# TensorE's warm-up as five products of 384 columns in place of fifteen of 128, in a graph network on eight cores

### Which function is being tuned?

```python
def block0(x, adj):                       # x: (8, 1024, 128), adj: (1024, 1024) of 0 and 1
    h = x @ others_weight
    u1, u2 = h @ a1, h @ a2               # the two halves of att_weight
    e = u1[:, idx1] + u2[:, idx2]         # (8, 1024, 1024)
    e = where(e >= 0, e, 0.1 * e)
    att = softmax(where(adj > 0, e, -9e15), axis=1)
    return att @ h + x @ self_weight

def block1(h, adj):
    for _ in range(5):
        m = adj @ h                       # in_matrix and out_matrix are both adj
        av = concatenate([m, m], -1)
        u3 = h @ u3_w.T + u3_b
        z = sigmoid(av @ w3_w.T + w3_b + u3)
        r = sigmoid(av @ w4_w.T + w4_b + u3)
        hv = tanh(av @ w5_w.T + w5_b + (r * h @ u5_w.T + u5_b))
        h = (1 - z) * h + z * hv
    return h

x = layernorm(x + block0(x, adj))
return layernorm(x + block1(x, adj))
```

### What does the change do?

A constant WARM of 384 is new. The tile `ones` becomes 384 columns wide in place of 128, filled by the same single memset. A warm-up product has the first 128 columns of `ones` as weights and all 384 as the moving operand, and writes 384 columns of bank 7. The six products ahead of the product with `natt` become two, the nine behind it three. TensorE waits for the first constant before it begins, as before. Nothing else differs.

```diff
--- before.py
+++ after.py
@@ -31,6 +31,7 @@
 
 AHEAD = 3
 PITCH = N + 16
+WARM = 3 * P
 
 
 def build_program(nc):
@@ -71,7 +72,7 @@
         gate_in = sb("gate_in", [P, 8, D])
         gate_sum = sb("gate_sum", [P, 3, D])
         bias_in = sb("bias_in", [P, 5])
-        ones = sb("ones", [P, P])
+        ones = sb("ones", [P, WARM])
         ws1 = sb("ws1", [P, D])
         minus_ones = sb("minus_ones", [P, P])
         natt = sb("natt", [P, 2 + P])
@@ -929,13 +930,13 @@
 
                 def warm_up(times, place=bank[7]):
                     for _ in range(times):
-                        pe.matmul(place[:, 0:P], ones[:], ones[:], start=True, stop=True)
-
-                warm_up(6)
+                        pe.matmul(place[:, 0:WARM], ones[:, 0:P], ones[:], start=True, stop=True)
+
+                warm_up(2)
 
                 pe.wait_ge(natt_ready, 1)
                 pe.matmul(nwa_psum, head_in[:, WOT:WOT + D], natt[:], start=True, stop=True).then_inc(nwa_in_psum, 1)
-                warm_up(9)
+                warm_up(3)
                 pe.wait_ge(x_loaded, 16)
```

### What does the profiler show before the change?

One profiled execution on the slowest core, in us unless ns is written; L12 is line 12 of the kernel. 1 busy time (PEld: TensorE's weight loads), 2 busy tenths in 40 slices (PEclk: granted clock), 3 DMA queues, 4 the chain that ended last, 5 costly groups with the idle time before them and its releaser, 6 DMA issues.

```text
span 116.3 us, 1729 instructions; the slowest of 8 cores (113.9 to 116.3 us)
## 1 busy us (share of the span) xinstructions
PE 108.2 (93%) x546; PEld 87.0 (75%) x546; DVE 69.5 (60%) x219; ACT 65.8 (57%) x143; POOL 52.4 (45%) x79
## 2 busy tenths in 40 slices
PE   6989998889999999999999999999999999999910
PEld 6969787779777887887877878778878778785800
DVE  0203698599993379722887525786247972245990
ACT  4007989583875887423777226783138752354980
POOL 3012559568874640980216910429404099727000
PEclk9999999999999999999999999999999999999997
DMA  2899999992000000000000000000000000000004
GB/s 27 111 313 307 311 306 359 405 386 80 0 3 6 0 0 0 0 0 0 0 0 3 6 0 0 0 0 0 0 0 0 6 0 0 0 0 0 0 12 168
DMA packets 3464, 8.16 MB, mean 70 GB/s; under 512 B 512, under 2 KB 1024, under 8 KB 3456
## 3 DMA queue, kind: packets, MB, share of 16 engines
q1 hardware_dynamic: 3312, 7.93, 22.0%
q10 hardware_dynamic: 144, 0.13, 0.3%
HBM read 5.44 MB, written 0.52 MB: 51 GB/s over the span
## 4 chain that ended last, share of the span: by engine, by line
PE 72%; DVE 3%; issue 2%; ACT 2%; POOL 1%; DVEq 0%; POOLq 0%
PE bank L1050 32%; PE bank L1063 6%; PE bank L1059 6%; PE bank L1060 6%; PE bank L1120 4%; PE bank L983 2%; PE bank L1071 2%; PE bank L1069 2%; PE bank L1078 2%; PE bank L1108 2%; PE bank L1104 2%; PE bank L1103 2%; ACT adj_in L569 2%; PE bank L1113 1%; PE bank L1003 1%
## 5 line engine op out<-in xcount | busy, mean ns | idle before, releaser
L1050 PE MATMUL bank<-adjT,hN_hi 128*128 128x512 f32 x80 | 23.8, 396 | 0.0
L1050 PE MATMUL bank<-adjT,hN_lo 128*128 128x512 f32 x80 | 22.8, 398 | 0.0
L393 POOL TENSOR_TENSOR adj_in<-adj_in,hT 128x512 f32<-128x512 f32 x6 | 7.8, 1294 | 27.0 <-ACT adj_in L523 27.0
L1050 PEld LDWEIGHTS bank<-adjT,hN_hi 128*128 128x128 f32 x80 | 14.8, 188 | 3.4 <-issue 0.4
L1050 PEld LDWEIGHTS bank<-adjT,hN_lo 128*128 128x128 f32 x80 | 14.6, 188 | 3.1
L792 DVE TENSOR_TENSOR m_lo<-bank,m_hi 128x512 fp32r<-128x512 f32 x10 | 6.9, 689 | 11.8 <-ACT m_hi L509 11.8
L509 ACT ACTIVATE m_hi<-bank 128x512 fp32r<-128x512 f32 x10 | 6.0, 599 | 13.1 <-PE bank L1050 13.1
L1059 PE MATMUL bank<-m_hi,gate_hi 128*128 128x512 f32 x29 | 12.6, 433 | 0.0
L1063 PE MATMUL bank<-m_lo,gate_hi 128*128 128x512 f32 x29 | 11.6, 400 | 0.0
L1060 PE MATMUL bank<-m_hi,gate_lo 128*128 128x512 f32 x29 | 11.4, 394 | 0.0
L388 POOL TENSOR_TENSOR hT_lo<-hT,hT_hi 128x512 fp32r<-128x512 f32 x8 | 10.3, 1291 | 0.7
(11 more groups left out here) (142 smaller groups left out, 226.3 us busy)
## 6 DMA issues: line engine op xcount, KB each, us to landing
adj_in<-adj_turned SPq DMA_DIRECT2D x8, 512.0 KB, 11.4
adjT<-adj_in SPq DMA_DIRECT2D x8, 256.0 KB, 9.1
xT<-x_turned SPq DMA_DIRECT2D x1, 512.0 KB, 6.3
gate_in<-gate_w SPq DMA_DIRECT2D x1, 512.0 KB, 9.3
out<-adj_in SPq DMA_DIRECT2D x1, 256.0 KB, 2.3
head_in<-head SPq DMA_DIRECT2D x1, 128.0 KB, 6.3
out<-adj_in SPq DMA_DIRECT2D x1, 128.0 KB, 1.8
out<-adj_in ACTq DMA_DIRECT2D x1, 128.0 KB, 2.2
```

The source lines that it names most:

```text
L393: pool.tensor_tensor(rest[u], rest[u], before(n)[u][:], ALU.mult).then_inc(rest_ready[u], 1)
L1050: i = pe.matmul(bM[o][:], part[k][:, q, :], adjT[:, k * HT + q, cols(o)], start=(first and part is parts[0] and q == 0), stop=(last and pa ...
```

### How long did it take before?

| | before |
|---|---|
| time, median of 3 runs | 118.23 us (117.98 to 128.04) |
| time of the profiled execution | 118.09 us |
| its span, slowest core (all cores) | 116.3 us (113.9 to 116.3) |
| granted TensorE clock, mean of a core | 0.985 to 0.997 |
| PE busy | 108.2 us (93%), 546 matmul passes |
| DVE, ACT, POOL busy | 69.5, 65.8, 52.4 us |
| the warm-up's line (L932) | 5.9 us busy, 30 passes for 15 products |
| share of the chain that ended last | PE 72%, of it the adjacency products (L1050) 32% |

### What did the forecast say?

The prediction took the warm-up as bound by its columns and the stage behind it by waits for the adjacency matrix. It added 0.0 to 0.3 us of delay to 118.23 us, giving 118.3 us, range 117.6 to 119.1.

### What happened to the run time?

Run time stayed within half a per cent, down by 0.45%.

| | before | after |
|---|---|---|
| time, median of 22 runs each, in turn | 117.99 us (117.14 to 128.04) | 117.33 us (116.81 to 120.64) |
| ratio to before | | 0.9955, 95% interval 0.9933 to 0.9976 |
| time of the profiled execution | 118.09 us | 117.17 us |
| spans of the eight cores | 113.9 to 116.3 us | 114.7 to 115.4 us |

The changed kernel is a little faster, by 0.45% in this comparison, clear of 1 with its interval. The forecast was 118.3 us, within 117.6 to 119.1: a small delay or none. The measured 117.33 us lies under that range.

A forecast was written before the change was run, and what follows sets the result against it.

The forecast's parts named there:

- the same work for the array: Warm-up on TensorE: both versions 1,920 columns, two passes each, bound by columns; fewer instructions take nothing off.
- The mean of 0.16 us a pass: Second warm-up batch before the change: eighteen passes from 4.15 to 7.17 us, the array changing to its faster level inside.
- the memset: Start of the kernel: tile ones three times as wide, about 0.28 us more, TensorE starting at about 1.28 instead of 1.00.
- the delay is absorbed: Waits for x until 7.55 us and for the adjacency matrix, 6.1 us on GpSimd, absorb most of the later start.
- that allowance: End of the kernel: 0.0 to 0.3 us of the warm-up's delay counted on 118.23 us.
- that fewer instructions do nothing: Warm-up on TensorE: small products bound by columns, not number, so fewer instructions take nothing off the batch.
- the limit of the stage: Stage behind the first real product: waits for the adjacency matrix, 6.1 us in six waits of GpSimd alone.
- the 118.23 of the first three: Whole kernel before the change: 118.23 us, the time on which the forecast counted its delay.
- the delay that was added in the forecast: Whole kernel: 0.0 to 0.3 us from the later warm-up start, counted on 118.23 for 118.3 us.
- the clock rival: Faster clock only behind first real products: half speed from 7.55 to about 14 us, 121.2 us; slower by over 2%: 0.04.

The follow-up runs named there:

- the three with the early fetch: Kernel before, unchanged, run again: 1.0014; 384-wide tile with fifteen products of 128 columns: 1.0039; changed kernel with 40 idle instructions: 1.0011.
- the coarse products alone: Against the kernel before: five products of 384 columns reading the 128-column tile three times over, tile and memset unchanged; ratio 0.9989 (0.9953 to 1.0025).

### Why was the prediction wrong, and where it was right?

**The main cause, as far as it is settled.** The change removes 40 instructions of TensorE, and with them a disturbance of the load of the adjacency matrix. In the kernel before, a block of TensorE's instructions (16 KB) is fetched through one of the DMA engines at 18.9 to 20.7 us, while the last tile of the matrix comes in. On two of eight cores it went ahead of packets of that tile. On the slowest core the fetch ended at 21.35 us, the last two 4 KB packets followed it, and their share landed at 22.54 us, 1.45 us behind the other fifteen. That core ended at 116.3 us, the others at 113.9 to 115.8. After the change the same fetch starts at 21.9 to 25.6 us, when the tile has landed, and the slowest core ends at 115.4 us.

**Why the landing sets the end.** In nine profiles of eight cores each, with different warm-ups, the end of a core comes 93.7 to 94.6 us after ScalarE starts on the eighth tile, 0.02 to 0.78 us behind its landing. Over the 72 cores the span follows that start (correlation 0.91) and not the start of the first product of x, which moved between 6.4 and 8.5 us (correlation -0.02).

**What shows it.** With 40 idle instructions added to the changed kernel the fetch returned to 18.9 to 20.5 us and the ratio to the kernel before was 1.0011 (0.9987 to 1.0036), against 0.9955 (0.9933 to 0.9976) without them, so the gain was gone although shape and tile were those of the change. With 48 KB more on one DMA engine ahead of the last tile its last share landed 1.40 us later and the kernel took 118.13 us in place of 117.05. The ratios of the four kernels with the late fetch were 0.9955, 0.9984, 0.9989 and, with 16 KB of data added, 0.9991; those of the three with the early fetch 1.0014, 1.0039 and 1.0011. On 4 of the 32 profiled cores with the early fetch the last share came over 1.2 us behind the rest, each time on the fetch's engine; on none of 32 with the late one, where the largest delay was 1.12 us. The executions whose spans are on record agree: in 78 with the early fetch the slowest core's span is on average 0.69 us over the median of its eight cores, in 49 with the late fetch 0.53 us.

**What stays open.** The size. Only the first comparison, 0.9955, stands clear of 1; the changed kernel measured again in a later job gave 0.9984 (0.9956 to 1.0013), and the coarse products alone 0.9989 (0.9953 to 1.0025). The interval of the kernel with the idle instructions sets it apart from 0.9955, but hardly from these two. The difference of the two spreads, 0.16 us, is 0.14% of the time. So the gain is put at 0.1 to 0.5%, and chance may hold a part of the first figure. Nor is a fetch always harmful: on 27 of the 32 cores with the early one the packet behind it was not the last tile's. And 16 KB of added data on one engine, ahead of the last tile, changed nothing (117.07 us against 117.05): the share behind them became the last of the tile on seven of the eight cores, and all had landed by 20.91 us, where 21.30 was the latest without them.

**Right: the same work for the array.** The prediction held that fifteen products of 128 columns are bound by their columns, as five of 384 are. The warm-up products ahead of the product with natt took 2.72 us before and 2.71 after (3.92 less 1.21), and the instructions saved took nothing off the warm-up. The mean of 0.16 us a pass that it read in the second batch (3.02 over 18 is 0.17) blends two paces: passes start 0.21 us apart up to the rise of the clock at 5.9 us and 0.11 us apart behind it.

**Nearly right: the memset.** The wider memset of `ones` was put at 0.28 us of later start; it was 0.21 us (1.00 to 1.21).

**Right in the changed kernel: the delay is absorbed.** Most of the later start was to vanish in the waits for the matrix, with up to 0.3 us left. With the idle instructions the first product of x came at 7.7 to 8.5 us, later than in the changed kernel (6.5 to 7.8), and the kernel was as fast as before. The wide tile with the fifteen small products is a doubt: its ratio of 1.0039 (1.0008 to 1.0070) is 0.5 us, above that allowance, with 0.1 to 0.8 us inside the interval. What made it slower is not shown.

**Wrong: that fewer instructions do nothing.** This is the step that failed. The prediction counted instructions only as time on TensorE and put their removal at nothing, with only a delay of 0.0 to 0.3 us in its sum. It treated the adjacency load, which it named as the limit of the stage, as a fixed thing that swallows delays, and didn't ask what else goes through the DMA engines then. In place of nothing, the removal moved the instruction fetch out of that load, which is worth 0.1 to 0.5%, in the first comparison 0.45%. The page before lists four packets of queue 8 as "instruction", and their place in time was to be had from the view of the DMA queues with a window. The late last tile was in the trace too: GpSimd waits 1.27 us for it on the slowest core and not at all on the fastest.

**Wrong: the level and the range.** The forecast was 118.3 us, 117.6 to 119.1. The median of the kernel before was 117.99 us over 22 runs in place of the 118.23 of the first three. Of the 0.97 us between 118.3 and 117.33, 0.24 is that; of the rest, 0.66 is the fall of the median and 0.07 the delay that was added in the forecast. A range whose lower end lay 0.4 us under 117.99 had no room for a fall in the spread of the cores.

**Not seen: the clock rival.** The strongest way to a slower time was to be the clock: a rise to the faster level behind the first real products, for 3 us more. The array went to its faster level (2.4 GHz from 1.2) at 4.2 to 7.4 us after the change and at 4.7 to 7.0 us before, by the records of the granted clock, and in both kernels before 8 us. On the core where it came at 7.4 us the passes of the second batch, 384 columns each, started 0.64 us apart up to the fifth, the slow level, where the fast one has 0.32. Its first product of x started at 7.80 us, the latest of the eight, and its span was 0.05 us over that of the next core, nothing of the 3 us.

### What carries over to other kernels?

When a time is that of the slowest of eight cores and every core waits for its last load, look at the spread of that landing before counting busy time: here the work ahead of 21 us counts only by when the last tile can be taken up. An instruction removed from a busy engine also moves its later instruction fetches, so place them in time (the queues' view with a window) and see whether one falls into the load that the kernel waits for. Whether it costs anything depends on the DMA engine that it meets: one that still has packets of that load, or one that is done with it. A gain of some tenths of a per cent is to be compared with an unchanged kernel and measured more than once before it is built upon.

### What did the runs show of the hardware that was not expected?

- An instruction block is a single packet of 16,384 bytes on queue 8. The first of a run takes 0.9 to 1.1 us while the data queue holds the engines to 90 to 100%, and the 4 KB packet behind it takes 0.44 in place of 0.16 us. A data packet of 16,396 bytes behind another takes 0.61 us (0.72 once). The Trainium skill ("Runtime: NRT & Kernel Launch", "Instruction fetch mechanics") calls crossing a block's boundary mostly hidden. TensorE agrees: on cores 0 and 1 before it is busy for all 30.00 us of 30 to 60 and of 60 to 90 us, with a fetch in each stretch. The traces add that the block can stand ahead of data that is waited for.
- Twenty passes and twenty weight loads fewer moved the first fetch by 2 to 5 us and the third (64.5 to 65.7 us on core 0) by 1.2.
- 48 KB on one of sixteen DMA engines, beside 8 MB in all, cost 1.08 us of 117; 16 KB cost nothing. The slack of that engine lay between.
- A wait that is long satisfied is not free on TensorE, though it cost nothing at the end here: behind the warm-up, at the 40 idle instructions, TensorE stood idle for 0.96 us on core 1 and waited for nothing that the profile shows, and the first product of x started at 7.7 to 8.5 us over the eight cores.
